# A routed FFN kernel: another order of GpSimd's last gathers, the b2 rows spread by TensorE, earlier statistics and a fourth direct tile

**Profiler page.** The page is one execution under the profiler, slowest core; times in us unless marked ns, Lnnn a source line. Parts: engine busy times, 40 slices in busy tenths (PEclk is TensorE's granted clock), DMA queues, the critical chain, the costliest instruction groups (busy, mean ns, idle before and its releaser), DMA issues.

```text
span 176.0 us, 4081 instructions
## 1 busy us (share of the span) xinstructions
PE 159.8 (91%) x1183; PEld 132.7 (75%) x1183; DVE 111.9 (64%) x434; ACT 90.2 (51%) x276; POOL 97.9 (56%) x117
## 2 busy tenths in 40 slices
PE   7497998999999699999999997998999999999930
PEld 3393445999999699946877783454999999999920
DVE  1838974455644487688798997985456664467550
ACT  3267342566556367852634454851655656666500
POOL 5430237777777748765235060617777777766640
PEclk9879999999999999999999999999999999999995
DMA  6999922243369422320000011031232459634440
GB/s 165 328 402 410 334 73 60 60 104 80 83 59 72 121 75 63 80 73 2 15 0 4 0 60 61 6 119 45 60 91 78 99 68 62 117 93 116 143 149 15
DMA packets 13956, 17.80 MB, mean 101 GB/s; under 512 B 2320, under 2 KB 8464, under 8 KB 13936
## 3 DMA queue, kind: packets, MB, share of 16 engines
q1 hardware_dynamic: 10432, 10.52, 17.8%
q0 software_dynamic: 2496, 5.12, 17.4%
q10 hardware_dynamic: 1008, 1.90, 3.1%
HBM read 11.57 MB, written 5.96 MB: 100 GB/s over the span
## 4 chain that ended last, share of the span: by engine, by line
PE 49%; DVE 15%; POOL 13%; DMA 10%; issue 8%; SPq 1%; POOLq 1%; ACT 0%; DVEq 0%
PE psH L514 13%; PE psY L524 12%; POOL xg L308 12%; DMA yg<-y_rows,slot_row 4%; PE psH L609 3%; DMA XIO<-x 3%; PE psV L575 2%; PE psD L592 2%; PE psT L506 2%; POOL yg L317 2%; PE psQ L575 2%; DVE lane_oh L813 2%; DMA xg<-xn_rows,row_of_slot 2%; PE psD L481 1%; PE psG L575 1%
## 5 line engine op out<-in xcount | busy, mean ns | idle before, releaser
L396 ACT ACTIVATE hid<-psH,w1c 128x128 f32<-128x128 f32 x184 | 52.6, 369 | 41.6 <-PE psH L514 40.7
L308 POOL DMA_INDIRECT xg<-xn_rows,row_of_slot x46 | 44.9, 977 | 23.9 <-issue 13.1
L514 PE MATMUL psH<-xgt,w1c 128*128 128x128 f32 x368 | 49.0, 276 | 0.1
L524 PE MATMUL psY<-W,hid 128*128 x352 | 46.8, 276 | 0.0
L514 PEld LDWEIGHTS psH<-xgt,w1c 128*128 128x128 f32 x368 | 44.7, 192 | 1.0 <-DVE w1c L851 0.5
L524 PEld LDWEIGHTS psY<-W,hid 128*128 128x128 f32 x352 | 42.9, 192 | 0.2
L317 POOL DMA_INDIRECT yg<-y_rows,slot_row x32 | 30.9, 966 | 13.6 <-issue 7.5
L851 DVE COPY w1c<-W 128x516 f32 x46 | 20.7, 451 | 17.9 <-issue 6.4
L856 DVE TENSOR_TENSOR ys<-psY,B 128x128 f32<-128x128 f32 x44 | 12.8, 291 | 21.1 <-PE psY L524 19.7
L293 POOL TENSOR_TENSOR rstd<-vare,neg_half 128x4 f32<-128x4 f32 x12 | 12.6, 1048 | 21.9 <-DVE vare L746 21.8
L470 PE MATMUL psH<-idle 128*128 128x512 f16 x84 | 18.9, 380 | 0.0
(11 more groups left out here) (169 smaller groups left out, 195.7 us busy)
## 6 DMA issues: line engine op xcount, KB each, us to landing
y_rows<-ys SPq DMA_DIRECT2D x43, 64.0 KB, 2.5
W<-w SPq DMA_DIRECT2D x1, 2064.0 KB, 10.0
W<-w SPq DMA_DIRECT2D x1, 2048.0 KB, 15.3
XIO<-x SPq DMA_DIRECT2D x4, 256.0 KB, 4.3
xn_rows<-XN ACTq DMA_DIRECT2D x4, 256.0 KB, 5.0
xn_rows<-XN SPq DMA_DIRECT2D x4, 256.0 KB, 2.0
xg<-xn_rows,row_of_slot POOLq DMA_INDIRECT x46, 2.7
B<-b SPq DMA_DIRECT2D x1, 512.0 KB, 16.4
```

What stands on the lines that cost most here:

```text
L308: pool.indirect_dma_start(out=xg[:, j, :], out_offset=None, in_=xn_dram[k], in_offset=bass.IndirectOffsetOnAxis(ap=row_of_slot[:, j:j + 1] ...
L396: nc.scalar.activation(hid[:, u, c * P:(c + 1) * P], psH[u][:, c * P:(c + 1) * P], ACT.Relu, bias=w1c[:, j % RING, F + c:F + c + 1]).then_ ...
L514: last = nc.tensor.matmul(psH[j % 2][:, c * P:(c + 1) * P], w1c[:, j % RING, c * P:(c + 1) * P], xgt[:, j % HRING, :], start=True, stop=True)
L524: last = nc.tensor.matmul(y_bank(j)[:, 0:H], hid[:, j % 2, c * P:(c + 1) * P], W2[:, bass.ds(e, 1), c * H:(c + 1) * H].rearrange("p e n -> ...
```

**Starting point.**

| quantity | before |
|---|---|
| median of 3 executions | 178.11 us (177.51 to 178.99) |
| the profiled execution | 177.77 us, span 176.0 us |
| mean granted TensorE clock | 0.977 |
| busy, share of the span | PE 91%, DVE 64%, POOL 56%, ACT 51% |
| chain that ended last, by engine | PE 49%, DVE 15%, POOL 13%, DMA 10%, issue 8% |
| one L308 / L317 gather (POOL) | 977 / 966 ns |

**Task.**

```python
def ffn(x, w_router, w1, b1, w2, b2):
    probs = softmax(x @ w_router)
    sel, wgt = argmax(probs), max(probs)
    for e in range(8):
        y = relu(x @ w1[e] + b1[e]) @ w2[e] + b2[e]
        out = out + ((sel == e) * wgt)[:, None] * y
    return out

x = x + 0.5 * ffn(layernorm(x), ...)
x = x + attn(layernorm(x), ...)      # projections, scan over time, norm, gate, projection
x = x + 0.5 * ffn(layernorm(x), ...)
```

**Patch.**

- The float32 b2 array (1024 values) is loaded to one partition, spread to 128 partitions by two products with a row of ones, put between the ranks' products and `keep_warm(28, ...)` of the first routing, and copied to SBUF by ScalarE. Before, one DMA wrote it to all partitions.
- The statistics of the last x group are taken ahead of `choose_first`, no longer inside the first `routing`.
- `DIRECT` goes from 3 to 4: ten (tile, group) pairs in place of six, turned in batches of 4, 4 and 2 after tiles 9, 11 and 13 (before: 3 and 3 after tiles 10 and 12). The weight matrices are still made one per tile from tile 4 on.
- In the second FFN, GpSimd's first five back-gathers alternate with the row gathers of tiles 18 to 22, and the adds begin at tile 13.

```diff
-DIRECT = 3
+DIRECT = 4
...
+        b2_row = sb("b2_row", [1, E * H])
+        ones_row = sb("ones_row", [1, P])
...
-        near_bank = [psD, psQ, psG]
+        b2_bank = [psD, psQ]
+        turned_bank = [psD, psQ, psG]
+        near_bank = [psV, psD, psQ, psG]
...
             for g in range(NG):
                 load_x(g, x_in[min(g, 2)])
+            sp.dma_start(b2_row[:, :], b2.unsqueeze(0)).then_inc(b2_in, 16)
             sp.dma_start(HALF[:, :], half).then_inc(half_in, 16)
             sp.dma_start(W1[:, :, :], w1.rearrange("e p n -> p e n")).then_inc(w1_in, 16)
             sp.dma_start(W2[:, :, :], w2.rearrange("e p n -> p e n")).then_inc(w2_in, 16)
-            sp.dma_start(B2[:, :, :].rearrange("p e n -> p (e n)"), b2.partition_broadcast(P)).then_inc(b2_in, 16)
...
-            def gather(k):
-                pool.wait_ge(row_sb[k], 1)
-                pool.wait_ge(xn_out[k], 16 * NG)
-                for j in range(NJ):
+            def gather(k, j0, j1):
+                if j0 == 0:
+                    pool.wait_ge(row_sb[k], 1)
+                    pool.wait_ge(xn_out[k], 16 * NG)
+                for j in range(j0, j1):
                     pool.indirect_dma_start(out=xg[:, j, :], out_offset=None, in_=xn_dram[k],
...
-            gather(1)
-            gather_back(1, 0, NT)
+            gather(1, 0, 18)
+            for j in range(18, NJ):
+                gather(1, j, j + 1)
+                gather_back(1, j - 18, j - 17)
+            gather_back(1, 5, NT)
...
             act.dma_start(AW[:, :], attn).then_inc(aw_in, 16)
+            act.wait_ge(b2_ps, 1)
+            for u in range(2):
+                nc.scalar.copy(B2[:, u * TG:(u + 1) * TG, :].rearrange("p e n -> p (e n)"), b2_bank[u][:, :]
+                               ).then_inc(b2_sb, 1)
             softmax_exp(0)
...
-                if j == 12:
-                    act.wait_ge(direct_ps, 1)
-                    nc.scalar.copy(by_lane[:, 0:3, :].rearrange("p n l -> p (n l)"), psD[:, 0:3 * P]
-                                   ).then_inc(by_lane_sb, 1)
-                if j == 14:
-                    act.wait_ge(direct_ps, 2)
-                    nc.scalar.copy(by_lane[:, 3:6, :].rearrange("p n l -> p (n l)"), psQ[:, 0:3 * P]
-                                   ).then_inc(by_lane_sb, 1)
-                if j == 20:
+                if j in (11, 13, 15):
+                    u = (j - 11) // 2
+                    act.wait_ge(direct_ps, u + 1)
+                    n = min(TG, len(PAIRS) - u * TG)
+                    nc.scalar.copy(by_lane[:, u * TG:u * TG + n, :].rearrange("p n l -> p (n l)"),
+                                   turned_bank[u][:, 0:n * P]).then_inc(by_lane_sb, 1)
+                if j == 18:
                     store_out(0, 4)
...
+                if k == 0:
+                    pe.wait_ge(b2_in, 16)
+                    pe.wait_ge(pool_set, 1)
+                    for u in range(2):
+                        last = nc.tensor.matmul(b2_bank[u][:, :], ones_row[:, :], b2_row[:, u * SEQ:(u + 1) * SEQ],
+                                                start=True, stop=True)
+                    last.then_inc(b2_ps, 1)
                 keep_warm(28, psH[0])
...
             def turn_weights(u):
-                for i in range(3 * u, 3 * u + 3):
+                for i in range(TG * u, min(TG * u + TG, len(PAIRS))):
                     pe.wait_ge(by_token_sb, i + 1)
-                    last = nc.tensor.transpose((psD, psQ)[u][:, (i - 3 * u) * P:(i - 3 * u + 1) * P],
+                    last = nc.tensor.transpose(turned_bank[u][:, (i - TG * u) * P:(i - TG * u + 1) * P],
                                                by_token[:, i, :], ident)
                 last.then_inc(direct_ps, 1)
...
                 tile(1, j)
-                if j == 10 or j == 12:
-                    turn_weights((j - 10) // 2)
-            pe.wait_ge(by_lane_sb, 2)
+                if j in (9, 11, 13):
+                    turn_weights((j - 9) // 2)
+            pe.wait_ge(by_lane_sb, 3)
...
-                if k == 0:
-                    ln_stats(0, NG - 1)
-                else:
+                if k:
                     ln_aggr(2, NG - 2)
                 dve.wait_ge(rank_ps[k], 1)
...
             ln_stats(0, 2)
+            ln_stats(0, 3)
             dve.wait_ge(cst_in, 16)
             choose_first(0)
...
-            done = {15: (0, 1), 16: (1, 3), 17: (3, 4), 18: (4, 6), 19: (6, 8), 20: (8, 10), 21: (10, 12)}
+            done = {13: (0, 1), 14: (1, 2), 15: (2, 3), 16: (3, 4), 17: (4, 5), 18: (5, 7), 19: (7, 8), 20: (8, 10), 21: (10, 12)}
             for j in range(NJ):
                 tile(1, j)
                 if j == 3:
                     weigh_direct()
                 if 4 <= j < 4 + len(PAIRS):
                     weights_by_token(j - 4)
                 for t in range(*done.get(j, (0, 0))):
                     combine_out(t)
-            for t in range(12, T_DIRECT):
-                combine_out(t)
```

More of the change, by code:

```diff
@@ L225, in program @@
         yg_in = sems("yg_in", NT)
-        add_sb, out_st = sem("add_sb"), sem("out_st")
+        add_sb, out_st, b2_ps, b2_sb = sem("add_sb"), sem("out_st"), sem("b2_ps"), sem("b2_sb")
         by_token_sb, by_lane_sb = sem("by_token_sb"), sem("by_lane_sb")
@@ L319, in gather_back @@
                                             ).then_inc(yg_in[t], 16)
+            nc.gpsimd.memset(ones_row[:, :], 1.0)
             nc.gpsimd.memset(neg_half[:, :], -0.5).then_inc(pool_set, 1)
@@ L326, in _ @@
                 rsqrt_x(0, g)
-            gather(0)
+            gather(0, 0, NJ)
             gather_back(0, 0, 9)
@@ L869, in start_ffn @@
                 if k == 0:
-                    dve.wait_ge(b2_in, 16)
+                    dve.wait_ge(b2_sb, 2)
             def tile(k, j):
@@ L914, in add_near @@
             def add_near(t):
-                dve.wait_ge(direct_ps, 2 + t - T_DIRECT + 1)
+                dve.wait_ge(direct_ps, 3 + t - T_DIRECT + 1)
                 return mark(v.tensor_tensor(X[:, t, 0:H], X[:, t, 0:H], near_bank[t - T_DIRECT][:, 0:H], ALU.add))
```

**Forecast.** It took the first routing up to its slot table, TensorE through the second FFN and GpSimd's last five gathers to set the end: 178.11 + 1.2 + 1.0 + 0.44 - 0.25 = 180.5, stated as 180.4 us, range 178.8 to 181.7.

**Effect.** Slower: a run takes 2.7% more time than it did.

The changed kernel took 182.98 us (median of 4 executions, 182.05 to 183.6) against 177.95 us before: ratio 1.027, interval 1.0203 to 1.0337. It is 5.0 us slower. The ratios here leave out executions over 1.5% above the fastest of their kernel; the medians and ranges do not, and the spread of the executions turns out to be part of the finding.

A forecast was written before the change was run, and what follows sets the result against it.

The forecast's parts named there:

- the two b2 products make the slot table 1.2 us late: First routing, TensorE: two float32 products of 0.88 us each go ahead of the slot table; row_of_slot comes about 1.2 us late.
- VectorE's earlier statistics are lost behind TensorE: First routing: the read at 17.20 comes forward by at most 0.9 us, but the table waits for TensorE, losing it.
- TensorE waits for the seventh and the ninth weight matrix, 0.4 and 0.6 us: Second FFN: VectorE makes these matrices behind tiles 11 and 13, where TensorE wants them directly; waits of 0.4 and 0.6 us.
- Four more transposes: Second FFN, TensorE: the four added transposes cost 0.44 us.
- The tail saves 0.25 us: GpSimd's last gathers: tile 19's store no longer holds one up, so idle of 0.55 us becomes 0.30, saving 0.25.
- The alternation moves only work with slack: Second FFN, GpSimd: alternating back-gathers with row gathers moves only work that has slack; no term in the sum.

**Why the prediction was wrong.**

The forecast was 180.4 us, slower, in a range of 178.8 to 181.7; measured were 182.98. The direction and the places were right, and one term was far too small.

**The step that failed: the two b2 products make the slot table 1.2 us late.** That took them at 0.88 us each and took the warming products behind them at the length they had. (Its own figures, a table from 24.2 us that takes 1.0 against one from 22.46 that takes 1.36, give 1.4 us rather than 1.2.) The order was right: TensorE held the table, and VectorE, whose one-hot matrices were ready by 22.7 us, waited 5.17 us for it. But the products have one row of weights, and in the profiled execution TensorE's granted clock fell to half while they ran. They took 2.54 us in place of the 1.76 forecast, and the 28 warming products 8.76 us to the table in place of 6.14. The table started 5.28 us later than before, the row numbers were ready 4.57 us later, and the second FFN began 4.42 us later. **This late table, from the b2 products and the half clock behind them, is the main cause: 4.4 of the 5.6 us between the two profiled executions.** With b2 loaded by DMA again and all else as changed, the kernel took 179.27 us, 0.66% above the kernel before. With the products doubled it took 184.94 us with one row in them and 181.37 us with the same values spread over all 128 rows; in the traces the warming then took 8.61 and 6.21 us. The half clock makes 3.3 us of the lateness of the table: with the same one-row products in a trace in which the clock stayed (only the order of the second FFN's gathers put back), 8.99 us lay between the ranks' scan and the table, against 12.32 in the changed kernel's trace and 7.06 before. The other 1.9 us is the products' own.

Even that own time need not reach the end. Spread over all rows, the two products left the kernel at 179.14 us, against 179.27 with b2 by DMA: the first gather started at 24.08 us with the full rows, and at 23.99 with the DMA, though its table was early.

That a product over 32 rows takes as long as one over 128 is stated in the Trainium skill, "TensorE: Matmul & The Clock Gate", section "Why this matters for your kernels"; the traces nearly agree at full clock, where a b2 product holds TensorE for 0.95 us with one row and for 0.86 us with all. What the row count changed here is above all what came after.

**VectorE's earlier statistics are lost behind TensorE.** Right: its read of the ranks came at 16.55 us in place of 17.20, and the time went into the wait for the table. With b2 back on the DMA the table came early, but the gather then waited for the stores of the normalised rows until 23.99 us.

**TensorE waits for the seventh and the ninth weight matrix, 0.4 and 0.6 us.** The mechanism was right, and the size low: 0.58 and 0.80 us. The last transposes of the two batches started 0.85 us behind the W2 products, where some 0.7 were forecast, and each, standing alone, held TensorE for 0.17 us in place of 0.11. With the matrices made two per tile both waits were gone and the second FFN took 1.39 us less. Four more transposes were put at 0.44 us, and cost that.

**The tail saves 0.25 us.** It gave back 0.67 us: from the start of the last tile's W2 products to the end of the span it is 9.3 us, against 10.0 before. The back-gathers no longer wait for tile 19, and the end passes to the products for the direct tiles. By this luck the second FFN's sum, 1.0 + 0.44 - 0.25 = 1.19 us, met the 1.18 us measured, with two terms off in opposite ways.

**The alternation moves only work with slack.** Right: with the old order of the gathers back, it was 49.98 us from the second FFN's first gather to its last tile's W2 products, against 49.95.

What stays open: in one of four repeated executions the changed kernel took 178.42 us at a mean clock of 0.998, so the fall doesn't come every time. What in an execution decides it was not tried, nor why one row lets the clock fall; and the full-row form's three executions above 182 us, of 14, left no trace.

**What to carry to other kernels.**

Before work goes into a stretch of fillers that keep TensorE warm, see whether the next stage waits for their end: here the table began within 0.1 us of it, so every product ahead moved the table by its full length. Then see what else the stage behind waits for: as the first gather needs the row stores too, the two full-row products made the kernel no longer than b2 by DMA (179.14 against 179.27 us). Count what a product lets the clock do to its followers beside its own length; spread over all rows, the same two products left the clock alone in both traces. And make an operand at least one tile before an engine in order asks for it: two matrices per tile took 1.39 us off the second FFN.

**What the runs showed of the hardware.**

The clock fell behind one-row products with TensorE fully busy in the records: in five of the six traces with them (from 17.7 to 24.5 us twice, from 15.5 to 25.7, from 16.3 to 19.7, from 20.1 to 23.5 us), and in none of the four traces without them, before the change included, did it fall in that stretch. In stretches of 1 us within a fall it is 0.50, as the Trainium skill, "TensorE: Matmul & The Clock Gate", Part 1, says of its two levels, 1.2 and 2.4 GHz.

The profile's clock can, it seems, miss a half-clock stretch at the start of an execution: with 20 warming products in place of 28 it stated 1.00 from 4 to 15 us while eight logits' products took 1.92 us in place of 1.06, the length that they have in the changed kernel's trace at a stated 0.50. The Trainium skill, "TensorE: Matmul & The Clock Gate", Part 1, warns that the clock's trace events have been seen to be unreliable and wants them cross-checked; the length of a known product is such a check.
